# One matmul per sequence for all four attention heads, with block-diagonal keys

## What was changed

Keys are written into `kblk`, a tile of 128 x (64 sequences x 4 heads x 32) in which head h fills only its own 32 partitions; POOL sets it to zero beforehand. ACT writes it with four instructions per group (32 partitions each) in place of one. One matmul per sequence then gives the scores of all four heads (128 partitions contracted, 32 weight columns, 128 moving columns), and one per sequence multiplies all channels of the values with the probabilities of all heads (32 partitions contracted, 128 weight columns, 128 moving columns); of its output only the blocks on the diagonal are used, and `take_heads` picks them out with four ACT instructions of 32 x 512 elements in place of four of 128 x 128. The bias of the values moves from DVE into `take_heads`. Scores, probabilities and transposed probabilities have their own buffer for each group, the scores of group g in bank g, and all scores are issued ahead of all values. The product with the reciprocal sums moves to POOL for groups 0 to 2; the last group's values are copied by ACT. `final_base` on POOL is issued one step later.

```diff
-        qdT = hT[:, 0, :].rearrange("p (n l) -> p n l", l=L)
-        kdT = hT[:, 1, :].rearrange("p (n l) -> p n l", l=L)
-        vd = hT[:, 2, :].rearrange("p (t n) -> p t n", n=D)
-        oT = hT[:, 3, :].rearrange("p (l n) -> p l n", n=N)
-        pd = ctxT[:, 0:1024].rearrange("p (s h n) -> p s h n", s=2, h=H1)
-        pdT = ctxT[:, 1024:2048].rearrange("p (s h n) -> p s h n", s=2, h=H1)
-        mxd = sb("mxd", [P, H1 * TG])
+        qdT = x0[:, :, :].rearrange("p t d -> p (t d)").rearrange("p (n l) -> p n l", l=L)
+
+        kblk = hT[:, :, :].rearrange("p c n -> p (c n)").rearrange("p (n h m) -> p n h m", h=H1, m=L)
+        vd = x1
+        oT = xT[:, :].rearrange("p (l n) -> p l n", n=N)
+        pd = ctxT[:, :].rearrange("p (g r m) -> p g r m", g=G, m=L)
+        pdT = kmT[:, :].rearrange("p (g r m) -> p g r m", g=G, m=L)
+        mxd = sb("mxd", [P, G, H1 * TG])
...
             def final_base(g):
-                pool.wait_ge(x3_ready, g + 1)
+                pool.wait_ge(norm_ready[SA], g + 1)
                 nc.gpsimd.tensor_tensor(xf[:, grp(g), :], x3[:, grp(g), :], spread(l2bb[:, :], TG),
                                         ALU.add).then_inc(xf_ready, 1)
+
+            def zero_keys(c):
+                nc.gpsimd.memset(hT[:, c, :], 0.0).then_inc(kblk_zero, 1)
...
-                if has(s - S_PV_C):
-                    final_base(s - S_PV_C)
+                if s in (S_PV_C - 1, S_PV_C):
+                    zero_keys(2 * (s - S_PV_C + 1))
+                    zero_keys(2 * (s - S_PV_C + 1) + 1)
                 if has(s - S_XD):
+                    final_base(s - S_XD)
                     self_base(s - S_XD)
...
+            for g in range(G - 1):
+                pool.wait_ge(rsd_ready, g + 1)
+                nc.gpsimd.tensor_tensor(pd[:, g, :, :], pd[:, g, :, :], along(rsd[:, g, :], L),
+                                        ALU.mult).then_inc(sd_weighed, 1)
...
+            def take_key_blocks(g):
+
+                act.wait_ge(kd_filled, g + 1)
+                act.wait_ge(kblk_zero, FC)
+                for h in range(H1):
+                    hs = slice(HD1 * h, HD1 * h + HD1)
+                    ins = nc.scalar.activation(kblk[hs, :, h, 8 * g:8 * g + 8],
+                                               ps[hs, 7, :].rearrange("p (n l) -> p n l", n=N),
+                                               ACT.Identity, bias=col[hs, IPB + 1:IPB + 2], scale=1.0)
+                ins.then_inc(kd_ready, 1)
+
             def take_heads(g):
 
                 act.wait_ge(od_filled, g + 1)
-                for k in range(4):
+                for h in range(H1):
+                    hs = slice(HD1 * h, HD1 * h + HD1)
                     ins = nc.scalar.activation(
-                        oT[:, :, 16 * g:16 * g + 16].rearrange("p l (q k) -> p k q l", k=4)[:, k],
-                        ps[:, 4 + k, 0:P].rearrange("p (q l) -> p q l", q=TG), ACT.Copy)
+                        oT[hs, :, 16 * g:16 * g + 16].rearrange("p l (q k) -> p k q l", k=4),
+                        ps[hs, 4:8, :].rearrange("p k (q r l) -> p k q r l", q=TG, r=H1)[:, :, :, h, :],
+                        ACT.Identity, bias=col[hs, IPB + 2:IPB + 3], scale=1.0)
                 ins.then_inc(od_ready, 1)
 
...
-                    take_proj(kd_filled, kd_ready, s - S_QK, 7, kdT, 1)
+                    take_key_blocks(s - S_QK)
...
+            act.wait_ge(vd_filled, G)
+            nc.scalar.activation(vd[:, grp(G - 1), :], ps[:, 7, :].rearrange("p (i n) -> p i n", n=D),
+                                 ACT.Copy).then_inc(vd3_ready, 1)
             for g in range(G):
                 act.wait_ge(sd_shifted, g + 1)
-                v = pd[:, g % 2, :, :]
+                v = pd[:, g, :, :]
                 nc.scalar.activation(v, v, ACT.Exp, scale=SCALE_D).then_inc(sd_exped, 1)
-                if g > 0:
-                    take_heads(g - 1)
+                if g > 1:
+                    take_heads(g - 2)
+            take_heads(G - 2)
             take_heads(G - 1)
 
...
             def head_scores(g):
 
-                if g >= 1:
-                    pe.wait_ge(sd_shifted, g)
                 for i in range(TG):
                     for k in range(4):
                         n = 4 * (g * TG + i) + k
-                        for h in range(H1):
-                            hs = slice(HD1 * h, HD1 * h + HD1)
-                            ins = mm(ps[L * k:L * k + L, h, i * L:(i + 1) * L], qdT[hs, n, :], kdT[hs, n, :])
+                        ins = mm(ps[L * k:L * k + L, g, i * P:(i + 1) * P], qdT[:, n, :],
+                                 kblk[:, n, :, :].rearrange("p h m -> p (h m)"))
                 ins.then_inc(sd_filled, 1)
 
             def head_values(g):
 
                 pe.wait_ge(pdT_ready, g + 1)
                 if g == 0:
-                    pe.wait_ge(vd_ready, G)
+                    pe.wait_ge(vd_ready, G - 1)
+                    pe.wait_ge(vd3_ready, 1)
                 else:
                     pe.wait_ge(od_ready, g)
                 for i in range(TG):
-                    for h in range(H1):
-                        for k in range(4):
-                            ks = slice(L * k, L * k + L)
-                            ins = mm(ps[HD1 * h:HD1 * h + HD1, 4 + k, i * L:(i + 1) * L],
-                                     vd[ks, g * TG + i, HD1 * h:HD1 * h + HD1],
-                                     pdT[ks, g % 2, h, i * L:(i + 1) * L])
+                    for k in range(4):
+                        ks = slice(L * k, L * k + L)
+                        ins = mm(ps[:, 4 + k, i * P:(i + 1) * P], vd[ks, g * TG + i, :],
+                                 pdT[ks, g, H1 * i:H1 * i + H1, :].rearrange("p h l -> p (h l)"))
                 ins.then_inc(od_filled, 1)
 
+            pe.wait_ge(qd_ready, G)
             head_scores(0)
             self_values(G - 1)
             for g in range(1, G):
                 head_scores(g)
-                head_values(g - 1)
-            pe.wait_ge(sd_shifted, G)
-            head_values(G - 1)
+            for g in range(G):
+                head_values(g)
             flat = oT[:, :, :].rearrange("p l n -> p (l n)")
             pe.wait_ge(od_ready, G)
...
                     normalise(A, s + 1, x0, xn)
-            dve.wait_ge(ld_bc, 16 * 6)
+            dve.wait_ge(ld_bc, 16 * 5)
 
             def take_values(g):
                 dve.wait_ge(vd_filled, g + 1)
-                nc.vector.tensor_tensor(vd[:, grp(g), :], ps[:, 4 + g, :].rearrange("p (i n) -> p i n", n=D),
-                                        spread(vbb[:, :], TG), ALU.add).then_inc(vd_ready, 1)
+                nc.vector.tensor_copy(vd[:, grp(g), :], ps[:, 4 + g, :].rearrange("p (i n) -> p i n",
+                                                                                  n=D)).then_inc(vd_ready, 1)
 
             def shift_heads(g):
                 dve.wait_ge(sd_filled, g + 1)
-                s = ps[:, 0:H1, 0:P].rearrange("p h (i m) -> p h i m", m=L)
-                mark(nc.vector.tensor_reduce(mxd[:, :].rearrange("p (h i) -> p h i", h=H1), s, axis=AX_X, op=ALU.max))
+                s = ps[:, g, :].rearrange("p (r m) -> p r m", m=L)
+                mark(nc.vector.tensor_reduce(mxd[:, g, :], s, axis=AX_X, op=ALU.max))
                 settle()
-                if g >= 2:
-                    dve.wait_ge(pdT_ready, g - 1)
-                nc.vector.tensor_tensor(pd[:, g % 2, :, :].rearrange("p h (i m) -> p h i m", m=L), s,
-                                        along(mxd[:, :].rearrange("p (h i) -> p h i", h=H1), L),
-                                        ALU.subtract).then_inc(sd_shifted, 1)
-
-            def weigh_heads(g):
+                nc.vector.tensor_tensor(pd[:, g, :, :], s, along(mxd[:, g, :], L), ALU.subtract).then_inc(sd_shifted, 1)
+
+            def sum_heads(g):
                 dve.wait_ge(sd_exped, g + 1)
-                v = pd[:, g % 2, :, :].rearrange("p h (i m) -> p (h i) m", m=L)
-                mark(nc.vector.tensor_reduce(sumd[:, g, :], v, axis=AX_X, op=ALU.add))
+                mark(nc.vector.tensor_reduce(sumd[:, g, :], pd[:, g, :, :], axis=AX_X, op=ALU.add))
                 settle()
-                mark(nc.vector.reciprocal(rsd[:, g, :], sumd[:, g, :]))
-                settle()
-                mark(nc.vector.tensor_tensor(v, v, along(rsd[:, g, :], L), ALU.mult))
-                settle()
-                if g >= 2:
-                    dve.wait_ge(od_filled, g - 1)
-                nc.vector.transpose(pdT[:, g % 2, :, :].rearrange("p h n -> p (h n)"),
-                                    pd[:, g % 2, :, :].rearrange("p h n -> p (h n)")).then_inc(pdT_ready, 1)
+                nc.vector.reciprocal(rsd[:, g, :], sumd[:, g, :]).then_inc(rsd_ready, 1)
+
+            def transpose_heads(g):
+                nc.vector.transpose(pdT[:, g, :, :].rearrange("p r m -> p (r m)"),
```

(38 more changed lines are left out.)

## The computation

```python
def _mha(x, w, b, ow, ob):              # x: (L=32, N=64, D=128), H = 4, HD = 32
    qkv = x @ w.T + b
    q, k, v = jnp.split(qkv, 3, axis=-1)
    rh = lambda t: t.reshape(L, N, H, HD).transpose(1, 2, 0, 3)
    q, k, v = (rh(q), rh(k), rh(v))
    scores = jnp.einsum('nhld,nhmd->nhlm', q, k) / np.float32(np.sqrt(HD))
    attn = jax.nn.softmax(scores, axis=-1)
    o = jnp.einsum('nhlm,nhmd->nhld', attn, v).transpose(2, 0, 1, 3).reshape(L, N, D)
    return o @ ow.T + ob
...
y1 = _ln(x + _mha(x, ...), ln1_g, ln1_b)
y2 = _ln(y1 + _moe(y1, ...), ln2_g, ln2_b)
```

## Baseline

| | before |
|---|---|
| median of 3 runs | 223.68 us (223.65 to 229.55) |
| span of the profiled execution, first to last instruction | 221.5 us |
| mean granted TensorE clock, share of full speed | 0.876 |
| PE busy | 167.5 us, 2177 matmuls |
| DVE busy | 155.9 us |
| ACT busy | 89.3 us |
| POOL busy | 78.8 us |

### Its profile

One profiled execution on the slowest core, in us unless ns is written; L12 is line 12 of the kernel. 1 busy time (PEld: TensorE's weight loads), 2 busy tenths in 40 slices (PEclk: granted clock), 3 DMA queues, 4 the chain that ended last, 5 costly groups with the idle time before them and its releaser, 6 DMA issues.

```text
span 221.5 us, 5372 instructions
## 1 busy us (share of the span) xinstructions
PE 167.5 (76%) x2177; PEld 133.8 (60%) x2177; DVE 155.9 (70%) x486; ACT 89.3 (40%) x206; POOL 78.8 (36%) x91
## 2 busy tenths in 40 slices
PE   0679797999589999698739645337994989999900
PEld 0456354858278687566517545237984988899800
DVE  3797881497777779997743866333975467789994
ACT  2268768442422729264532132111561026447200
POOL 2323560261851322464460000000669402348461
PEclk9999999999959999799997965555898599999985
DMA  5826994000000000000000000000000000000131
GB/s 150 244 45 154 369 293 114 3 0 3 0 1 0 0 3 1 3 0 0 0 3 0 3 6 7 3 3 3 0 0 3 0 0 3 1 1 3 47 90 52
DMA packets 12066, 8.93 MB, mean 40 GB/s; under 512 B 1685, under 2 KB 9961, under 8 KB 12041
## 3 DMA queue, kind: packets, MB, share of 16 engines
q1 hardware_dynamic: 12042, 8.60, 13.5%
HBM read 7.54 MB, written 1.05 MB: 39 GB/s over the span
## 4 chain that ended last, share of the span: by engine, by line
PE 38%; DVE 32%; issue 13%; POOL 8%; ACT 5%; DMA 1%; DVEq 0%; POOLq 0%; ACTq 0%
PE ps L644 35%; DVE xn L1023 9%; DVE stats L1011 5%; POOL rstd L339 5%; DVE mv L1015 2%; DVE ctxv L1023 2%; PE ps L655 2%; ACT prob L497 2%; DVE prob L1108 2%; DVE x L1113 1%; DMA x<-in_x 1%; POOL xn L434 1%; POOL ctxv L433 1%; DVE veps L1018 1%; DVE x L1065 1%
## 5 line engine op out<-in xcount | busy, mean ns | idle before, releaser
L339 POOL TENSOR_TENSOR rstd<-veps,minus_half 128x4 f32<-128x4 f32 x19 | 19.6, 1030 | 69.0 <-DVE veps L1018 69.0
L1023 DVE TENSOR_SCALAR xn<-x,mv,rstd 128x128 f32<-128x128 f32 x64 | 34.2, 595 | 11.4 <-POOL rstd L339 11.4
L644 PE MATMUL ps<-wc,ctxT 128*128 128x128 f32 x256 | 33.7, 290 | 0.6 <-ACT vmT L618 0.6
L644 PEld LDWEIGHTS ps<-wc,ctxT 128*128 128x128 f32 x256 | 31.6, 203 | 1.6 <-issue 0.8
L1011 DVE BATCH_NORM_STATS2 stats<-x 128x6 f32<-128x128 f32 x96 | 20.9, 281 | 4.2 <-DMA x<-in_x 3.6
L1246 DVE COPY_PREDICATED vmT<-kept,ps 128x256 f32<-128x256 int16 x56 | 19.3, 436 | 3.3 <-PE ps L644 2.0
L345 POOL TENSOR_TENSOR rstd<-veps,minus_half 128x4 f32<-128x4 f32 x5 | 5.1, 1029 | 43.9 <-DVE veps L1018 43.9
L655 PE MATMUL ps<-ident,xn 128*128 128x128 f32 x64 | 11.8, 316 | 8.5 <-DVE xn L1023 8.5
L644 PEld LDWEIGHTS ps<-w1T,hT 128*128 128x128 f32 x128 | 16.5, 210 | 1.5 <-issue 1.5
L644 PE MATMUL ps<-w1T,hT 128*128 128x128 f32 x128 | 16.6, 292 | 0.0
L644 PE MATMUL ps<-xT,w1T 128*128 128x512 f32 x32 | 15.2, 596 | 1.4 <-ACT hT L490 1.4
(11 more groups left out here) (150 smaller groups left out, 349.8 us busy)
## 6 DMA issues: line engine op xcount, KB each, us to landing
w1s<-in_L_ffn_w SPq DMA_DIRECT2D x1, 2048.0 KB, 9.8
x<-in_x SPq DMA_DIRECT2D x4, 256.0 KB, 3.9
ctxv<-in_ctx SPq DMA_DIRECT2D x8, 128.0 KB, 3.5
out<-xn SPq DMA_DIRECT2D x4, 256.0 KB, 2.3
ip_rows<-in_L_ffn_in_proj_w SPq DMA_DIRECT2D x1, 192.0 KB, 3.3
w_rows<-in_L_xattn_Wk SPq DMA_DIRECT2D x1, 64.0 KB, 2.9
w_rows<-in_L_xattn_Wv SPq DMA_DIRECT2D x1, 64.0 KB, 2.5
w_rows<-in_L_xattn_Wq SPq DMA_DIRECT2D x1, 64.0 KB, 2.3
```

The lines of the kernel that those rows point to most:

```text
L339: nc.gpsimd.tensor_tensor(rstd[:, grp(g)], veps[:, grp(g)], minus_half[:, :], ALU.pow).then_inc(rstd_ready[s], 1)
L644: return nc.tensor.matmul(o, lhsT, rhs, start=start, stop=stop)
L1023: ins = nc.vector.tensor_scalar(dst[:, t, :], src[:, t, :], mv[:, t, 0:1], rstd[:, t:t + 1], ALU.subtract, ALU.mult)
```

## Expected

PE's instruction supply was taken to pace the 28.40 us stretch, then a DVE and ACT chain: 6.6 plus four rounds of 3.8 makes 21.8; 223.68 - 6.6 = 217.1. Predicted 217 us, 8 in 10 between 211.5 and 222.

## Timing with the edit

The edit cost 3.1% of the run time.

The change made the kernel slower: the ratio of the changed kernel to the one before is 1.0309, 95% interval 1.0234 to 1.0384. Four executions took 231.50, 231.66, 237.77 and 237.92 us, beside 223.74 us median before. Ratio and profile are of the lower pair, since the upper pair ran at a lower granted clock (0.856 beside 0.864); the lower pair's 231.58 over 223.74 would be 1.035, inside the interval. The profiled execution took 231.66 us with a span of 229.9 us, 8.4 more than the 221.5 of before.

What follows compares the result with a forecast made beforehand.

Steps and rivals of the forecast that it cites:

- PE's supply of instructions held the stretch: First scores to output projection: 12.7 of 15.0 us idle before small matmuls has no visible cause and should nearly vanish.
- DVE's chain: Start of the stretch: shifts, sums and POOL's product, about 0.7 us a pass; first transpose ends about 6.6 us in.
- a head copy would cost what a plain pass of 512 elements costs: ACT's copy in each round: four passes, each like the exponential's 0.63 us, so 2.5 us in place of 1.03.
- the bad case: ACT's strided writes at 1.04 us: head copies 0.41 more each, last four key blocks 0.35 more; time 225 us.
- the values of a group would take 1.3 us: Value matmuls of each round: sixteen took 0.68 us at full clock, so about 1.3 at the granted 0.61.
- the key blocks would put nothing on the path: Ahead of the stretch: four ACT passes of 0.69 us from 118.57 end at 121.3, before the stretch begins.
- nothing after the projection changes: After the output projection: time unchanged, so the whole kernel gains only the stretch's 6.6 us.
- The sum for the stretch, 21.8 us: First scores to output projection: 6.6 us plus four rounds of 3.8 (15.2), 6.6 less than 28.40.
- The strongest way to a slower kernel: ACT's strided writes cost like the permuted copy, 1.04 us; head copies and key blocks add 8.0, giving 225 us.

## Looking back

### Why the prediction was wrong

The kernel took 231.6 us and not 217, and the main cause is ACT's copies of the heads. One value matmul for all heads leaves the wanted results on the diagonal of a product four times too wide, so ACT needs four passes of 512 elements a group instead of four of 128; each writes elements 256 bytes apart and took 1.11 us, 4.5 us a group for about 1.05 before. They wait for the group's value matmuls and hold the next group's, because all groups use the same four banks. With the order of these writes changed, so that 32 elements lie side by side, and the projection reading accordingly, a copy took 0.68 us and the stretch from first row maxima to output projection went from 33.81 to 26.36 us (28.31 before the change); 7.0 of these 7.45 us are the copies. Of the 8.4 us by which the span grew, 5.5 lie in this stretch and 4.1 in the way from the first residual of the third block to it; ahead of that 1.1 were gained. The ratio to the kernel before went from 1.031 to 0.989 [0.979, 0.998]; the medians of all executions, 226.48 us and 226.52 for the kernel before, show no gain.

- **That PE's supply of instructions held the stretch, and that fewer matmuls would free it:** right. The unexplained gaps of about 2 us between batches of small matmuls, 11.7 us of the chain of waits, are gone. With the small value matmuls put back three of them returned (2.17 us in one round), and the packets that load instructions numbered 17 before, 11 after and 14 with the values put back, in step with six gaps, none and three.
- **That DVE's chain would let the first values start after about 6.6 us:** nearly right, 7.17 us measured (125.55 to 132.72).
- **That a head copy would cost what a plain pass of 512 elements costs, 0.63 us, 2.5 us a group:** this step failed. It measured 1.11 and 4.5; four groups are 18.0 us instead of 10, an error of 8.0. The row for the right price was at hand: the permuted copy ahead of the projections, 1.04 us, writes with a step of 128 bytes, and it was used only for the bad case. The head copies of before wrote with the 256-byte step too: four of 128 elements took 1.03 us together, as long as that one pass of 512.
- **That the values of a group would take 1.3 us:** mis-sized. They measured 1.71 in the first round and 2.12 in the others, with 0.14 of hand-over: 8.6 us in all for 5.2, an error of 3.4. The row used as a yardstick, 16 records in 0.68 us, was eight matmuls and not sixteen, since each float32 matmul is recorded twice; and 0.68 us over 0.61 is 1.1, not 1.3.
- **That the key blocks would put nothing on the path, with POOL's zeroing not priced at all:** wrong. The way from the first residual to the first row maxima took 40.21 us for 36.14. POOL's zeroing beside DVE stretched a normalisation from 1.10 to 3.82 us, net 1.6 on the way; the key copies held back ACT's copy of the last group's input, by 1.4; the PE work after that, at a lower granted clock (0.65 beside 0.80), made up the other 1.1. With the zeros left out and one key copy a group it was 35.91 us. Only the 1.6 came again in every kernel with the zeroing. With the order of the head writes changed, the same key copies and a granted clock of 0.95 for 0.83 ahead of the stretch, the way took 36.32 us; so the other 2.5 are not shown to be a steady price of the key copies.
- **That nothing after the projection changes:** right, 70.54 us for 70.58.

The sum for the stretch, 21.8 us, was thus low by 0.6, 8.0 and 3.4 us. The strongest way to a slower kernel had been named correctly, strided writes on ACT, and given 225 us; it was taken for the exception although the trace already held copies at about that price, and it left out what PE adds to each round and the later start.

The Trainium skill has the outline in "TensorEngine Tiling (Array Packing)", section "PSUM Bottleneck": packing the array speeds up the matmuls and not the emptying of PSUM, which can become the bottleneck; it advises to use both ACT and DVE for it. Here the matmuls were merged and not packed, and the trace shows the same outcome: PE busy 11.8 us, ACT 20.95 us in the stretch. That DVE, idle for most of it after its last transposes, could take half of the copies was not tried.

### What to carry to other kernels

When matmuls are merged so that part of the product is thrown away, price the copies out of PSUM before the matmuls. Here, in a stretch of 33.81 us, the step of the writes was worth 7.45 us, a second set of banks 6.56, and going back to small value matmuls with their short copies 7.61. Price a copy by a row that writes in the same pattern, not by one of the same size. If a permutation is needed, look for the engine that does it at the least charge: the projection's first group took 2.00 us with the permuted heads as weights and 2.09 with the plain ones, at the same granted clock.

### What the hardware showed that was not expected

ACT's passes of 32 x 512 elements from PSUM took 1.11 us with writes 256 bytes apart and 0.68 us with runs of 32 elements, nothing else changed in them; the key copies, in runs of 8 elements, also took 0.68. The page "SBUF — State Buffer" of the Trainium skill, in its remark on cachelines (section "Door 1: The DMA port swizzle"), says that SBUF works in lines of 16 bytes and that an access to a new line each time pays a penalty; the trace agrees for ACT's writes, at 0.43 us for 512 elements. The size of a line no run tests.

POOL's zeroing of 2 x 2,048 elements, 3.55 us, held up DVE for most of its length: four normalisations of 128 x 128 took 3.82 us beside it and 1.11 without it. PE's reading of weights with a step of 128 bytes cost nothing that shows: 2.00 us for the projection's first group beside 2.09 with the weights in a row, at a granted clock of 0.50 in both. (The whole projection, 5.56 us beside 5.90, ran at 0.71 beside 0.61 and does not compare.)

Each of the gaps of about 2 us in a run of short matmuls began 0.4 to 0.9 us after a packet of 16,384 bytes started on the queue of instructions: six such pairs before the change and three with the small value matmuls put back.
